# Graph passes of a four-layer graph network: TensorE takes the gathered items four at a time instead of one at a time

## Chip, cores and metric

One Trainium2 chip, one core of it. The metric is the device time of one execution in microseconds (us); several executions of the kernel are timed and their median is given.

## What is computed

A graph of 6250 nodes with 128 features each and 200,000 edges, sorted by destination, passes through four layers (a graph convolution, a gated graph network, an attention layer, a message-passing network), each followed by a residual sum and a layer norm. The change touches the second layer alone, which does this twice (l = 0, 1):

```python
trans = jnp.einsum('nh,tdh->tnd', h, edge_W[l])      # a table: 8 edge types x nodes x 128
msgs = trans[edge_type, src]                          # one row of it for every edge
agg = jax.ops.segment_sum(msgs, dst, num_segments=num_nodes)
h = _gru_cell(agg, h, gru_wih[l], gru_whh[l], gru_bih[l], gru_bhh[l])
h = jax.nn.relu(h)
```

## The kernel before

The kernel is written engine by engine, with semaphores set by hand; each stage is a block that all engines enter and leave together. `aggregate` (L880) is the stage that sums messages over edges. It is built four times: for what is left over of the convolution and of the attention layer (`rest`, two slots), for the message-passing network (`attr=True`, four slots), and for the two passes of the gated graph network, which have neither and `sl=2 * SL`, that is eight slots (L1752). The profile calls both of these passes ggnn_edges.

The edges stand in 112 groups of 1792 (14 columns of 128). An **item** is one group together with the window of 128 destination nodes into which its edges fall; a pass has 112 items, which are worked through in 14 **turns** of eight, one slot for each item of a turn. The work on one item runs over four engines:

- GpSimd (L978 to L987) waits until the slot's row numbers are there (`picked`) and the slot's last item has been added (`added`), then issues 14 indirect DMAs, one per column, each of which fetches 128 rows of the table into `G[:, s, c, :]`. They count up the slot's own semaphore `gathered[s]`.
- VectorE builds the item's one-hot matrices with two instructions (`one_hot`, L1013 to L1025). There are two buffers for them, `OH[:, s % 2]`, so the one-hots of item s + 2 can't be written before item s is multiplied.
- TensorE (L1086 to L1098) waits for the gather (L1091), the one-hots (L1092) and the sum two items back (L1095), then issues 14 matmuls into one of two PSUM areas `wp[s % 2]`, and counts up `product`.
- VectorE waits for `product`, adds the area to `acc` (L1053), and copies the row numbers of the item that will use this slot next into `rid` (`pick`, L1056). Its order for each s is: one-hots of s + 1, sum of s, pick for s (L1045 to L1056).

The turns are split over seven **chunks** of 896 nodes (`chunk`, L1058 and L1100). After the last turn of a chunk TensorE, VectorE and ScalarE do the chunk's own work: the gated unit (L1490 to L1517) and, in the first pass, the next table (L1350). GpSimd's loop knows nothing of chunks; it runs ahead as far as slots are free. A pass ends when its last chunk is done, and the next stage begins behind a barrier: in the second pass VectorE clears `acc` and picks eight times before GpSimd may start.

```python
for s in range(sl):                                         # TensorE, one turn
    k = i * sl + s
    pe.wait_ge(gathered[s], i * 16 * GC + 16 * GC)
    pe.wait_ge(oh_ready, k + 1)
    pe.wait_ge(added, k + sl - 1)
    for c in range(GC):
        mm = pe.matmul(wp[s % 2], G[:, s, c, :], OH[:, s % 2, c, :], start=c == 0, stop=c == GC - 1)
    mm.then_inc(product, 1)
```

That is TensorE's loop as it stands for these two passes. What the other engines wait for is not touched.

Of the kernel before, what the change touches and what calls it, by code (L numbers as in the profile page):

```python
# [45 lines left out]
GC = 14  # L46
# [65 lines left out]
def build(nc, x, xT, src, dst, edge_type, edge_weight, edge_attr, wpack, mats, rowpack, colpack, out):  # L112
# [30 lines left out]
    def sems(prefix, names):  # L143

        made = [nc.alloc_semaphore(name=f"{prefix}_{n}") for n in names.split()]
        in_stage.extend(made)
        return made
# [8 lines left out]
    with ExitStack() as whole:  # L156
# [48 lines left out]
        def W(i, n=1):  # L205
            return wt_early[:, i * P:(i + n) * P] if i < W_HEADS else wt_late[:, (i - W_HEADS) * P:(i - W_HEADS + n) * P]
# [665 lines left out]
        def turns(eng, to, c, body):  # L872

            t0 = eng.value_load(to[0:1, ds(c, 1)], min_val=0, max_val=KCAP // SL)
            t1 = eng.value_load(to[0:1, ds(c + 1, 1)], min_val=0, max_val=KCAP // SL)
            with eng.If(t0 < t1):
                with eng.Fori(t0, t1) as i:
                    body(i)

        def aggregate(name, table, index, stage, rest=None, attr=False, sl=SL):  # L880
# [3 lines left out]
            with ExitStack() as ctx:  # L884
# [7 lines left out]
                hs = sl // 2  # L892
# [7 lines left out]
                gathered = sems(name, " ".join(f"gathered{s}" for s in range(sl)))  # L900
# [20 lines left out]
                with nc.Block() as block:  # L921
# [153 lines left out]
                    @block.tensor  # L1075
                    def _(pe):
                        def items(i):
                            def attr_product(s):
                                pe.wait_ge(attr_in[s], i * 16 + 16)
                                for q in range(GC // 2):  # L1080
                                    mm = pe.matmul(ep[:, q, :], at_[:, s, q, :], W(W_M1E, 2), start=True, stop=True)  # L1081
                                mm.then_inc(ep_ready, 1)

                            if attr:
                                attr_product(0)
                            for s in range(sl):  # L1086
                                k = i * sl + s
                                if attr and s + 1 < sl:
                                    pe.wait_ge(summed, k + 1)
                                    attr_product(s + 1)  # L1090
                                pe.wait_ge(gathered[s], i * 16 * GC + 16 * GC)  # L1091
                                pe.wait_ge(oh_ready, k + 1)  # L1092
                                if factored or attr:
                                    pe.wait_ge(rows_ready, k + 1)
# [5 lines that stand above are left out]
                        def chunk(c, end):  # L1100
                            turns(pe, to, c, items)
                            pe.wait_ge(acc_ready, c + 1)
                            end(pe, c)
                            pe.wait_ge(done, c + 1)

                        if rest:
                            for c in range(NCH):
                                chunk(c, run.tensor if c else run.tensor_front)
                            run.tensor_late(pe, NCH - 1)
                        else:  # L1110
                            with pe.Fori(0, NCH) as c:
                                chunk(c, run.tensor)
# [1282 lines left out]
```

## Time and profile before

| | us |
|---|---|
| median of 3 runs | 10789.55 |
| lowest and highest run | 10788.13, 10790.81 |
| span of the profiled execution | 10787.3 |
| first pass, first to last gather issued | 2787.30 to 4748.42 |
| second pass, first to last gather issued | 4807.28 to 6774.87 |
| GpSimd, TensorE, VectorE busy, whole span | 4871.8, 6086.2, 5239.6 |

For the profiled execution the span is the time that is known, 2.25 us under the median of the timed runs. Engines are named PE (TensorE), DVE (VectorE), ACT (ScalarE), POOL (GpSimd), SP. A busy time is the time in which the engine's own records lie; "idle before" is the engine's idle time just ahead of a group of instructions, with what ended most of it ("issue": nothing that the profile shows). Every matmul of this kind (float32) leaves two records, so an item's 14 matmuls are 28 records. In the timeline, instructions of one line that follow one another are merged into one row with their count.

### The profile page before, as it was taken

How to read it: one execution, taken by the hardware profiler on the slowest of the kernel's cores; microseconds unless marked ns; L12 is line 12 of the kernel's file. 1: busy time of each engine (PE TensorE's matmuls, PEld its weight loads, DVE VectorE, ACT ScalarE, POOL GpSimd, SP SyncE). 2: the span in 40 equal slices, each digit the busy share in tenths (PEclk: the TensorE clock that was granted, in tenths of full speed). 3: DMA queues.
4: the chain of work that ended last, by engine and by line, in shares of the span. 5: the costliest groups of instructions: out<-in, count | busy, mean ns of one | idle time of the engine just before them, and what ended most of it. 6: DMA issues, size and time to landing. Idle time of an engine off the chain costs nothing. (4 is left out here: it accounts for less than half of the span.)

```text
span 10787.3 us, 166167 instructions
## 1 busy us (share of the span) xinstructions
PE 6086.2 (56%) x60710; PEld 5248.2 (49%) x60711; DVE 5239.6 (49%) x7210; ACT 1520.2 (14%) x4256; POOL 4871.8 (45%) x5701
## 2 busy tenths in 40 slices
PE   4666659997433334443333333586999635545554
PEld 3333339995233333323333333486999634444444
DVE  7888878885211111121122222597888743323333
ACT  3666640001100000000000000132000001101101
POOL 2111110001577777757777777001000147777775
PEclk7777779998666666666666666555999867767776
DMA  1000032223222122221111111475322112222222
GB/s 46 0 0 0 0 46 83 83 83 118 79 66 66 53 66 66 66 72 53 52 52 52 52 52 52 163 292 190 112 93 92 63 54 79 79 80 79 73 79 73
DMA packets 322858, 798.38 MB, mean 74 GB/s; under 512 B 157570, under 2 KB 196012, under 8 KB 303436
## 3 DMA queue, kind: packets, MB, share of 16 engines
q1 hardware_dynamic: 147804, 423.30, 11.6%
q0 software_dynamic: 153216, 312.49, 10.2%
q10 hardware_dynamic: 21744, 61.34, 1.4%
q8 instruction: 59, 0.97, 0.0%
q14 instruction: 35, 0.29, 0.0%
HBM read 714.98 MB, written 81.79 MB: 74 GB/s over the span
## 5 line engine op out<-in xcount | busy, mean ns | idle before, releaser
L984 POOL DMA_INDIRECT ggnn_edges_G<-trans_d,ggnn_edges_rid x3136 | 2975.5, 949 | 1199.3 <-issue 955.1
L1097 PE MATMUL ggnn_edges_PS<-ggnn_edges_OH,ggnn_edges_G 128*128 128x128 f32 x6272 | 1176.8, 373 | 2317.1 <-DMA ggnn_edges_G<-trans_d,ggnn_edges_rid 2207.2
L1097 PEld LDWEIGHTS ggnn_edges_PS<-ggnn_edges_OH,ggnn_edges_G 128*128 128x128 f32 x6272 | 1136.7, 285 | 2361.7 <-issue 2360.2
L984 POOL DMA_INDIRECT mpnn_edges_G<-msg_d,mpnn_edges_rid x1568 | 1499.8, 956 | 659.5 <-issue 473.0
L1053 DVE TENSOR_TENSOR acc<-acc,ggnn_edges_PS 128x128 f32 x224 | 64.6, 288 | 2510.7 <-PE ggnn_edges_PS L1097 2510.7
L1081 PE MATMUL mpnn_edges_PS<-wt_late,mpnn_edges_at 128*128 128x256 f32 x1568 | 545.3, 522 | 682.1 <-DVE mpnn_edges_G L1040 339.9
L620 ACT ACTIVATE prep_OJF<-prep_OJ,prep_fld 128x98 bf16<-128x98 bf16 x3136 | 848.9, 362 | 555.0 <-DVE prep_OJ L676 555.0
L1081 PEld LDWEIGHTS mpnn_edges_PS<-wt_late,mpnn_edges_at 128*128 128x128 f32 x1568 | 414.8, 272 | 794.1 <-DVE mpnn_edges_G L1040 361.1
L826 PE MATMUL prep_PS<-prep_OJF,prep_OHr 128*128 128x490 bf16 x1582 | 580.7, 549 | 211.5 <-DVE prep_OHr L705 211.5
L1040 DVE TENSOR_TENSOR mpnn_edges_G<-mpnn_edges_G,mpnn_edges_PS 128x1792 f32<-128x1792 f32 x112 | 226.3, 2020 | 878.9 <-DMA mpnn_edges_G<-msg_d,mpnn_edges_rid 702.0
L1018 DVE SCALAR_TENSOR_TENSOR ggnn_edges_OH<-dstI,ggnn_edges_itm,ggnn_edges_PS 128x896 f32<-128x896 f32 x448 | 491.6, 1144 | 228.7 <-issue 164.1
L1298 PE MATMUL gcn_GP<-gcn_hd,gcn_msg 128*128 128x128 f32 x4802 | 580.2, 278 | 0.0
L1298 PE MATMUL heads_GP<-heads_hd,heads_msg 128*128 128x128 f32 x4802 | 578.6, 278 | 0.0
L1097 PE MATMUL mpnn_edges_PS<-mpnn_edges_OH,mpnn_edges_G 128*128 128x128 f32 x3136 | 416.2, 297 | 244.3 <-ACT mpnn_edges_G L961 244.3
L1298 PEld LDWEIGHTS gcn_GP<-gcn_hd,gcn_msg 128*128 128x128 f32 x4802 | 553.3, 193 | 0.0
L1298 PEld LDWEIGHTS heads_GP<-heads_hd,heads_msg 128*128 128x128 f32 x4802 | 551.6, 192 | 0.1
L1097 PEld LDWEIGHTS mpnn_edges_PS<-mpnn_edges_OH,mpnn_edges_G 128*128 128x128 f32 x3136 | 410.7, 212 | 254.2 <-issue 249.5
L1499 ACT ACTIVATE ggnn_edges_OH<-ggnn_edges_PS,bcol 128x896 f32<-128x896 f32 x14 | 14.1, 1007 | 3653.1 <-PE ggnn_edges_PS L1493 3653.1
L984 POOL DMA_INDIRECT gcn_edges_G<-gcn_d,gcn_edges_rid x28 | 29.3, 1045 | 1078.9 <-DVE gcn_edges_rid L1002 1070.6
L593 POOL COPY prep_dg<-dstI 128x14 int32 x112 | 28.6, 256 | 1074.9 <-PE prep_PS L835 587.0
L984 POOL DMA_INDIRECT gat_edges_G<-heads_d,gat_edges_rid x28 | 29.7, 1061 | 1020.4 <-DVE gat_edges_rid L1002 1012.1
L826 PEld LDWEIGHTS prep_PS<-prep_OJF,prep_OHr 128*128 128x128 bf16 x1582 | 204.9, 136 | 545.8 <-issue 347.1
(454 smaller groups left out, 10933.6 us busy)
## 6 DMA issues: line engine op xcount, KB each, us to landing
ba_rows<-slot_d SPq DMA_DIRECT2D x49, 3136.0 KB, 11.4
HB<-slot_d SPq DMA_DIRECT2D x49, 1568.0 KB, 6.3
heads_rows<-slot_d SPq DMA_DIRECT2D x49, 1568.0 KB, 6.3
ggnn_edges_G<-trans_d,ggnn_edges_rid POOLq DMA_INDIRECT x3136, 2.5
mpnn_edges_at<-in_edge_attr SPq DMA_DIRECT2D x112, 448.0 KB, 3.6
trans_d<-gcn_edges_tb ACTq DMA_DIRECT2D x49, 512.0 KB, 2.7
trans_d<-ggnn_edges_tb ACTq DMA_DIRECT2D x49, 512.0 KB, 3.0
mpnn_edges_G<-msg_d,mpnn_edges_rid POOLq DMA_INDIRECT x1568, 2.5
```

The lines of the kernel that those rows point to most:

```text
L593: nc.gpsimd.tensor_copy(dg[:], dstI[:, ds(g * GC, GC)])
L620: ins = act.activation(OJF[:, par, c, f, :], OJ[:, par, c, :], ACT.Copy, scale=fld[:, par, f, c:c + 1])
L826: mm = pe.matmul(placed[par], OHr[:, par, c, :], OJF[:, par, c].rearrange("p f b -> p (f b)"), start=c == 0, stop=c == GC - 1)
L984: pool.indirect_dma_start(G[:, s, c, :], None, table, bass.IndirectOffsetOnAxis(ap=rid[:, s, c:c + 1].bitcast(U32), axis=0)).then_inc(gath ...
L1018: oh = V.scalar_tensor_tensor(out=OH[:, s % 2, :, a * HP:(a + 1) * HP], in0=over(dst_of[:, ds(g[s] * GC, GC)], HP), scalar=itm[:, s, 0:1], ...
L1040: V.tensor_tensor(out=ga, in0=ga, in1=ep, op=ALU.add).then_inc(summed, 1)
L1053: V.tensor_tensor(out=acc[:, ds(col, P)], in0=acc[:, ds(col, P)], in1=wp[s % 2], op=ALU.add).then_inc(added, 1)
L1081: mm = pe.matmul(ep[:, q, :], at_[:, s, q, :], W(W_M1E, 2), start=True, stop=True)
L1097: mm = pe.matmul(wp[s % 2], G[:, s, c, :], OH[:, s % 2, c, :], start=c == 0, stop=c == GC - 1)
L1298: mm = pe.matmul(accp, msg[:, par, b, :], hd[:, par, b, :], start=j == 0, stop=j == NT - 1)
L1499: act.activation(rg, gp[0], ACT.Sigmoid, bias=bcol[:, rz:rz + 1]).then_inc(gates, 1)
```

## The change

At the first and at the fifth slot of a turn, TensorE now waits for the gathers of four slots; at the other six slots it waits for none. `hs` is half the number of slots (L892), four in these two passes. The other three uses of `aggregate` keep their wait.

```diff
@@ -1088,7 +1088,11 @@
                                 if attr and s + 1 < sl:
                                     pe.wait_ge(summed, k + 1)
                                     attr_product(s + 1)
-                                pe.wait_ge(gathered[s], i * 16 * GC + 16 * GC)
+                                if rest or attr:
+                                    pe.wait_ge(gathered[s], i * 16 * GC + 16 * GC)
+                                elif s % hs == 0:
+                                    for later in range(s, s + hs):
+                                        pe.wait_ge(gathered[later], i * 16 * GC + 16 * GC)
                                 pe.wait_ge(oh_ready, k + 1)
                                 if factored or attr:
                                     pe.wait_ge(rows_ready, k + 1)
```

No instruction that computes or moves data changes its place. What changes is which of TensorE's instructions carry a wait for a gather. Semaphores are printed by the name that their number had first in the program: setup_x_in, setup_src_in, setup_dst_in, setup_typ_in, setup_wgt_in, setup_w_in, setup_small_in and setup_iotas stand here for `gathered[0]` to `gathered[7]`, h_taken for `oh_ready`, setup_stored for `added`. TensorE before, in a turn of the first pass, the first two slots, the fifth and the last two:

```order
L1092 ISA [waits setup_x_in]
L1095 REGISTER_ALU [waits h_taken]
L1097 MATMUL ggnn0_edges_PS<-ggnn0_edges_OH,ggnn0_edges_G 128x128 [waits setup_stored]
L1097 MATMUL ggnn0_edges_PS<-ggnn0_edges_OH,ggnn0_edges_G 128x128 x13
L1092 REGISTER_ALU [waits setup_src_in]
...
L1092 REGISTER_ALU [waits setup_wgt_in]
...
L1095 REGISTER_ALU [waits h_taken,setup_small_in]
...
L1095 REGISTER_ALU [waits h_taken,setup_iotas]
```

And now, the same places (the lines have moved down by four):

```order
L1096 ISA [waits setup_dst_in,setup_typ_in,setup_src_in,setup_x_in]
L1099 REGISTER_ALU [waits h_taken]
L1101 MATMUL ggnn0_edges_PS<-ggnn0_edges_OH,ggnn0_edges_G 128x128 [waits setup_stored]
L1101 MATMUL ggnn0_edges_PS<-ggnn0_edges_OH,ggnn0_edges_G 128x128 x13
L1096 REGISTER_ALU
...
L1096 REGISTER_ALU [waits setup_small_in,setup_iotas,setup_w_in,setup_wgt_in]
...
L1099 REGISTER_ALU [waits h_taken]
```

The eight waits for gathers now stand in two places, four ahead of the first slot and four ahead of the fifth; the waits for the one-hots and for the sums stand at every slot as before.

## Rows read from the trace of the kernel before

**Rows 1.** The page, costliest groups: gathers, products and sums of both passes.
```profile
L984 POOL DMA_INDIRECT ggnn_edges_G<-trans_d,ggnn_edges_rid x3136 | 2975.5, 949 | 1199.3 <-issue 955.1
L1097 PE MATMUL ggnn_edges_PS<-ggnn_edges_OH,ggnn_edges_G 128*128 128x128 f32 x6272 | 1176.8, 373 | 2317.1 <-DMA ggnn_edges_G<-trans_d,ggnn_edges_rid 2207.2
...
L1053 DVE TENSOR_TENSOR acc<-acc,ggnn_edges_PS 128x128 f32 x224 | 64.6, 288 | 2510.7 <-PE ggnn_edges_PS L1097 2510.7
```

**Rows 2.** Waits of POOL: who waited for what, us in total, times, longest.
```profile
POOL ggnn_edges_G L984 <- issue: 955.1, 3134, 0.3
...
POOL ggnn_edges_G L984 <- DVE ggnn_edges_rid L1002: 244.2, 2, 186.2
```

**Rows 3.** Timeline of POOL: start, us, instruction, idle before; each pass's first and last gather.
```profile
2787.30 0.94 POOL L984 DMA_INDIRECT ggnn_edges_G<-trans_d,ggnn_edges_rid  x1 [186.25 <-DVE ggnn_edges_rid L1002]
...
4748.42 0.94 POOL L984 DMA_INDIRECT ggnn_edges_G<-trans_d,ggnn_edges_rid  x1 [0.30 <-issue]
4807.28 0.94 POOL L984 DMA_INDIRECT ggnn_edges_G<-trans_d,ggnn_edges_rid  x1 [57.91 <-DVE ggnn_edges_rid L1002]
...
6774.87 0.94 POOL L984 DMA_INDIRECT ggnn_edges_G<-trans_d,ggnn_edges_rid  x1 [0.30 <-issue]
6830.12 0.18 POOL L1780 IOTA real<- 128x49 f32 x1 [54.31 <-ACTq L1777]
```

**Rows 4.** Timeline of PE, the first pass's last items and last chunk.
```profile
4751.30 5.03 PE L1097 MATMUL ggnn_edges_PS<-ggnn_edges_OH,ggnn_edges_G 128*128 128x128 f32 x28 [12.41 <-DMA ggnn_edges_G<-trans_d,ggnn_edges_rid]
4758.47 1.01 PE L1490 MATMUL ggnn_edges_PS<-acc,wt_early 128*128 x2 [2.14 <-DVEq L1062]
...
4766.84 0.92 PE L1493 MATMUL ggnn_edges_PS<-HB,wt_early 128*128 x2
```

**Rows 5.** Timeline of DVE, the first pass's last sum.
```profile
4756.56 0.29 DVE L1053 TENSOR_TENSOR acc<-acc,ggnn_edges_PS 128x128 f32 x1 [16.43 <-PE ggnn_edges_PS L1097]
```

**Rows 6.** Timeline of PE, after a chunk's end inside the second pass: three items waiting.
```profile
6635.60 4.96 PE L1097 MATMUL ggnn_edges_PS<-ggnn_edges_OH,ggnn_edges_G 128*128 128x128 f32 x28 [12.30 <-DMA ggnn_edges_G<-trans_d,ggnn_edges_rid]
...
6688.62 8.85 PE L1097 MATMUL ggnn_edges_PS<-ggnn_edges_OH,ggnn_edges_G 128*128 128x128 f32 x56 [7.17 <-DVE ggnn_edges_OH L1018]
6698.62 3.39 PE L1097 MATMUL ggnn_edges_PS<-ggnn_edges_OH,ggnn_edges_G 128*128 128x128 f32 x28 [1.15 <-DVE ggnn_edges_OH L1018]
```

**Rows 7.** Timeline of DVE, the same stretch.
```profile
6694.58 0.29 DVE L1053 TENSOR_TENSOR acc<-acc,ggnn_edges_PS 128x128 f32 x1 [3.98 <-PE ggnn_edges_PS L1097]
...
6696.28 2.21 DVE L1018 SCALAR_TENSOR_TENSOR ggnn_edges_OH<-dstI,ggnn_edges_itm,ggnn_edges_PS 128x896 f32<-128x896 f32 x2 [0.68 <-issue]
6698.41 0.28 DVE L1053 TENSOR_TENSOR acc<-acc,ggnn_edges_PS 128x128 f32 x1
...
6699.39 2.20 DVE L1018 SCALAR_TENSOR_TENSOR ggnn_edges_OH<-dstI,ggnn_edges_itm,ggnn_edges_PS 128x896 f32<-128x896 f32 x2 [0.62 <-issue]
6702.23 0.29 DVE L1053 TENSOR_TENSOR acc<-acc,ggnn_edges_PS 128x128 f32 x1 [0.64 <-PE ggnn_edges_PS L1097]
```

**Rows 8.** Timeline of PE, the second pass's last items and last chunk.
```profile
6725.10 6.23 PE L1097 MATMUL ggnn_edges_PS<-ggnn_edges_OH,ggnn_edges_G 128*128 128x128 f32 x28 [12.62 <-DMA ggnn_edges_G<-trans_d,ggnn_edges_rid]
...
6777.75 5.54 PE L1097 MATMUL ggnn_edges_PS<-ggnn_edges_OH,ggnn_edges_G 128*128 128x128 f32 x28 [11.90 <-DMA ggnn_edges_G<-trans_d,ggnn_edges_rid]
6785.43 1.61 PE L1490 MATMUL ggnn_edges_PS<-acc,wt_early 128*128 x2 [2.14 <-DVEq L1062]
...
6795.49 0.92 PE L1493 MATMUL ggnn_edges_PS<-HB,wt_early 128*128 x2
```

**Rows 9.** Timeline of DVE, the second pass's last sum.
```profile
6783.52 0.29 DVE L1053 TENSOR_TENSOR acc<-acc,ggnn_edges_PS 128x128 f32 x1 [16.42 <-PE ggnn_edges_PS L1097]
```

**Rows 10.** Windows: stretch, its length, busy us of PE, PEld, DVE, ACT, POOL, granted clock, DMA.
```profile
4751.00:4754.00 3.00, 2.70 (x12) 2.71 (x13) 0.00 (x0) 0.00 (x0) 0.00 (x0) 0.50 0.00 0
4755.00:4757.00 2.00, 1.33 (x12) 1.14 (x11) 0.29 (x1) 0.00 (x0) 0.00 (x0) 1.00 0.00 0
...
6695.00:6702.00 7.00, 5.85 (x51) 5.48 (x49) 4.87 (x7) 0.00 (x0) 5.48 (x6) 1.00 0.20 56
```

## The prediction

> **What bounds the kernel now.** I read the page's costliest groups first, since they tell which engine the two passes belong to. GpSimd's 3136 gathers (14 for each of 224 items) are busy for 2975.5 us, and of their 1199.3 us of idle time 955.1 us are put down to nothing but issue; TensorE's products for the same items are busy for 1176.8 us and idle for 2317.1 us, nearly all of it until a gather lands; the sums on VectorE wait for TensorE [rows 1]. So the chain runs from GpSimd to TensorE to VectorE. The question is whether it ever runs back. The waits of GpSimd answer that: over both passes it waited for something other than its own issue twice, 244.2 us together, both times for the row numbers in `rid` [rows 2], and the timeline shows these to be the first gather of either pass [rows 3]. In between, no gather ever waited for a free slot, the chunk ends included.
>
> So a pass is a straight line of gathers with a tail. From the first to the last gather of the first pass it is 4748.42 - 2787.30 = 1961.1 us, of the second 6774.87 - 4807.28 = 1967.6 us, for 1567 gathers each 1.25 to 1.26 us apiece [rows 3]. An item thus takes 14 x 1.25 = 17.5 us of GpSimd, while TensorE needs 1176.8 / 224 = 5.25 us for it [rows 1]. Behind the last gather comes the tail: the last item's product, its sum, the chunk's work, the barrier, and the next stage's start. It takes 57.91 us of GpSimd's idle time after the first pass and 54.31 us after the second [rows 3], and nothing else of the program runs beside it. In the tail alone TensorE is on the path.
>
> **The change, part by part.**
>
> *Inside a pass: nothing.* The first of four items now waits 3 x 17.5 = 52 us longer for TensorE, and behind it in TensorE's queue wait the other three and, at a chunk's end, the chunk's work. For the sums wait VectorE and, through `picked` and `added`, GpSimd and SP's small loads. GpSimd's next need of such a slot, though, comes only after it has filled the other four, 4 x 17.5 = 70 us after the last of these four was gathered. Four items in one go take about 17 us (below), so 53 us of cover are left. The tightest place is a chunk's end. From the last item's start to the next item's start TensorE was away for 6688.62 - 6635.60 = 53.0 us there [rows 6]; with some 11 us more that is 64 us. The first four items of the next turn are gathered after 70 us, so TensorE is then waiting for them again, and their sums end at about 70 + 17 = 87 us. GpSimd needs the first of those slots after 8 x 17.5 = 140 us. I cost all of this at 0; without that cover every us beyond 140 would be a us lost at each of twelve chunk ends.
>
> *TensorE's faster products inside a pass: nothing either.* An item on its own begins at a granted clock of 0.50 (the 1.2 GHz level) and ends at 1.00 (2.4 GHz) [rows 10] and takes 5.03 to 6.23 us [rows 4, 8]; items that follow at once take 3.1 to 3.4 us [rows 6]. TensorE will be busy for less, beside gathers that take as long as before.
>
> The Trainium skill, "TensorE: Matmul & The Clock Gate", section "HAM oscillation — how this bites in real kernels", says that a TensorE that keeps idling for its data falls back to half clock each time, and advises to put its work together. The rows agree as to the clock, the product after a wait starting at 0.50 [rows 10]; by that advice alone TensorE would save some 300 us (worked out under the rivals), but the sum goes by who waits, and it gets none of it.
>
> *The tail of each pass: four items instead of one.* Before, when the last gather lands, TensorE owes one item: from its start to its sum's start 4756.56 - 4751.30 = 5.26 us and 6783.52 - 6777.75 = 5.77 us [rows 4, 5, 8, 9]. Now it owes four. The trace has nearly the same thing already: after a chunk's end three items lie ready, with one-hots for two, as they will now. There the sums of the three start at 6694.58, 6698.41 and 6702.23 [rows 7]. The third product did not follow the second at once; it waited 1.15 us for one-hots that VectorE could write only after the first sum (2.21 us of one-hots, begun 1.70 us after that sum) [rows 6, 7]. The fourth item's one-hots were ready at 6699.39 + 2.20 = 6701.59 [rows 7], before the third product's end at 6698.62 + 3.39 = 6702.01 [rows 6], so a fourth item follows at once. It then costs what the second of the pair did: the pair took 8.85 us, the first ended 0.23 us (as in rows 4 and 5: 5.26 less 5.03) before its sum at 6694.58, so after 5.73 us, which leaves 3.1 us [rows 6, 7]. Fourth sum: 6702.23 + 3.1 = 6705.4, that is 10.8 us after the first. At the last slot no further one-hots stand before the sum. Two passes: **+21.6 us**.
>
> *Given back in the tail.* The chunk's work begins with the gated unit's 12 matmuls. In the first pass TensorE had reached the upper level, and they took 4766.84 + 0.92 - 4758.47 = 9.29 us [rows 4]; in the second they began at the lower one and took 6795.49 + 0.92 - 6785.43 = 10.98 us [rows 8]. After 16 us of work with one gap of about 1 us, TensorE should be at the upper level both times: **-1.7 us** in the second pass.
>
> Sum: 21.6 - 1.7 = +19.9 us on the profiled span of 10787.3, so 10807.2. The median of the runs is 2.25 us above that span: **10809.5 us**, 0.18% more.
>
> Bounds of the one price that the trace shows only in part, the run of four. Below: no wait for one-hots and every later item at 3.1 us, 9.4 us per pass, with the gated unit gaining 1.7 us in both passes: 18.8 - 3.4 = +15.4. Above: the clock does not rise in the run and every item takes the longest lone item's 6.23 us [rows 8]: 4 x 6.23 + 0.23 - 5.26 = 19.9 us and 19.4 us, together +39. I stay near the lower end, because the run after the chunk's end had 1.00 over its last 7 us, its gap included [rows 10].
>
> **The rivals.**
>
> - *TensorE's time counts after all (faster).* 224 products alone cost 1176.8 us [rows 1]; in 56 runs of four, each about 5.7 + 3.1 + 3.4 + 3.1 = 15.3 us, they cost 857 us. If TensorE set the pace the kernel would end 320 us sooner, near 10470. For it speaks only that TensorE waits 2207.2 us in front of its matmuls. Against it: what it waits for is GpSimd, and GpSimd waits for nobody [rows 2]. 3 in 100, taken together with any smaller gain, such as the few gathers that are slow at chunk ends becoming quicker.
> - *The clock does not hold in the run of four (slower).* Its place is the two tails, its price the upper bound above, up to +39 us, 10828. It decides if the gap for the one-hots, or the run's lighter load, takes TensorE back to 1.2 GHz; from the second slow item on, each adds about 3 us, so one per pass already brings the sum to +26 us. Against it stands the 1.00 through just such a gap [rows 10]. 7 in 100.
> - *GpSimd runs out of slots at chunk ends (slower).* Its point is worked out above: the first sum after a chunk's end later than 140 us after the last gather. I find about 76 us. 3 in 100; each us beyond is paid twelve times.
> - *The change does not show at all.* If the last items' products were hidden in the tail, nothing would change: 10789.5. Against it: the matmuls of the chunk follow the last sum by 1.91 us [rows 4, 5], and GpSimd sits idle until the next stage [rows 3]. 4 in 100. That the waits sit as the diff says is seen in the order of TensorE's instructions.
>
> **How the numbers follow.** The forecast, +15 to +25 us, has the remaining 83 in 100. A measurement of this kernel tells a change from none at about 0.2%, here 21.6 us, and my sum lies just below. The lone item before varies between 5.0 and 6.2 us [rows 4, 8] and the gated unit by 1.7 us, with where the clock's steps fall; I split the forecast 59 below and 24 above that bound. Same: 59 + 4 = 0.63. Slower: 24 + 7 + 3 = 0.34. Faster: 0.03. The range: the forecast's own +15 to +25 is 10804.5 to 10814.5; it takes in part of the case in which one slow item per pass is added (+26) and a margin for a smaller tail, and reaches from 10802 to 10819.
>
> **What would show it.** Right: GpSimd's waits in the two passes still two, its span from first to last gather still 1961 and 1968 us, its idle time behind the last gather about 68.7 and 63.4 us; the last four items of each pass in one run of some 16 us with a gap of about 1 us ahead of the third; TensorE's products near 860 us, its granted clock in the passes lower or not much higher, since most of the time it idles. Wrong: gathers that wait for `rid` or a sum inside a pass, a gather period other than 1.25 us, or a tail that did not grow by some 10 us.

## The result and the profile after

| | before | after |
|---|---|---|
| median of 19 runs, us | 10789.06 | 10809.58 |
| lowest and highest run | 10785.11, 10792.84 | 10801.10, 10815.85 |
| span of the profiled execution | 10787.3 | 10807.8 |

The ratio is 1.0019, with a 95% interval of 1.0012 to 1.0026: 20.5 us slower, where 10809.5 us, 20 us slower, had been forecast.

The page of the kernel after has these for the lines of [rows 1] (L1101 is the old L1097):

```profile
L984 POOL DMA_INDIRECT ggnn_edges_G<-trans_d,ggnn_edges_rid x3136 | 2977.2, 949 | 1211.3 <-issue 948.1
L1101 PE MATMUL ggnn_edges_PS<-ggnn_edges_OH,ggnn_edges_G 128*128 128x128 f32 x6272 | 847.1, 303 | 2672.7 <-DMA ggnn_edges_G<-trans_d,ggnn_edges_rid 2604.8
...
L1053 DVE TENSOR_TENSOR acc<-acc,ggnn_edges_PS 128x128 f32 x224 | 64.1, 286 | 2595.1 <-PE ggnn_edges_PS L1101 2595.1
```

A gather is as long as it was, 949 ns. TensorE's products now cost 847.1 us instead of 1176.8, and the 330 us saved stand as waiting: its idle time ahead of these products rose by 355.6 us, and the kernel became longer, not shorter. A busy time that falls by more than a quarter on an engine that waits was worth nothing here.

The waits of GpSimd, as in [rows 2], with the first step after the second pass:

```profile
POOL ggnn_edges_G L984 <- issue: 948.1, 3111, 0.3
...
POOL ggnn_edges_G L984 <- DVE ggnn_edges_rid L1002: 263.2, 25, 187.0
...
POOL real L1784 <- ACTq L1781: 63.1, 1, 63.1
```

The second line has 25 waits where it had two, but 187.0 us is the start of the first pass and 69.2 us that of the second (next fence); the other 23 share 7.0 us, 0.3 us each, which is the gap that stands between any two gathers. They are gaps that happened to end near a copy, not waits. So inside a pass GpSimd still waits for nobody. TensorE, for its part, waits for gathers ahead of each of its 56 runs of four, those behind a chunk's end included:

```profile
PE ggnn_edges_PS L1101 <- DMA ggnn_edges_G<-trans_d,ggnn_edges_rid: 2604.8, 56, 86.2
```

The first sum of a turn comes 77.6 to 81.0 us after the last gather of the turn before it, in all 26 places inside the passes, where the prediction had 76 us and GpSimd needs it after 140. GpSimd's timeline, as in [rows 3]:

```profile
4747.52 0.94 POOL L984 DMA_INDIRECT ggnn_edges_G<-trans_d,ggnn_edges_rid  x1 [0.31 <-issue]
4817.66 0.94 POOL L984 DMA_INDIRECT ggnn_edges_G<-trans_d,ggnn_edges_rid  x1 [69.20 <-DVE ggnn_edges_rid L1002]
```

With the first gather at 2785.8 and the last at 6786.36, the stretches compare like this:

| stretch, us | before | after | difference |
|---|---|---|---|
| up to the first gather | 2787.3 | 2785.8 | -1.5 |
| first pass, first to last gather | 1961.1 | 1961.7 | +0.6 |
| idle behind it | 57.9 | 69.2 | +11.3 |
| second pass, first to last gather | 1967.6 | 1968.7 | +1.1 |
| idle behind it | 54.3 | 63.1 | +8.8 |
| the rest | | | +0.2 |

20.1 of 20.5 us lie in the two stretches of idle time. The rest is small only in sum: from GpSimd's first step behind the second pass to the message-passing network's first gather this pair differs by +2.5 us, and in that network's gathers, first to last, by -2.3 us, though the change touches neither. TensorE at the end of the first pass and of the second, as in [rows 4] and [rows 8]:

```profile
4750.60 8.49 PE L1101 MATMUL ggnn_edges_PS<-ggnn_edges_OH,ggnn_edges_G 128*128 128x128 f32 x56 [53.09 <-DMA ggnn_edges_G<-trans_d,ggnn_edges_rid]
4760.35 6.51 PE L1101 MATMUL ggnn_edges_PS<-ggnn_edges_OH,ggnn_edges_G 128*128 128x128 f32 x56 [1.26 <-DVE ggnn_edges_OH L1018]
4769.00 1.01 PE L1494 MATMUL ggnn_edges_PS<-acc,wt_early 128*128 x2 [2.14 <-DVEq L1062]
...
4777.36 0.92 PE L1497 MATMUL ggnn_edges_PS<-HB,wt_early 128*128 x2
...
6789.44 7.97 PE L1101 MATMUL ggnn_edges_PS<-ggnn_edges_OH,ggnn_edges_G 128*128 128x128 f32 x56 [53.57 <-DMA ggnn_edges_G<-trans_d,ggnn_edges_rid]
6798.68 6.51 PE L1101 MATMUL ggnn_edges_PS<-ggnn_edges_OH,ggnn_edges_G 128*128 128x128 f32 x56 [1.27 <-DVE ggnn_edges_OH L1018]
6807.32 1.01 PE L1494 MATMUL ggnn_edges_PS<-acc,wt_early 128*128 x2 [2.13 <-DVEq L1062]
...
6815.69 0.92 PE L1497 MATMUL ggnn_edges_PS<-HB,wt_early 128*128 x2
```

and VectorE at the end of the first pass, as in [rows 5] and [rows 7]:

```profile
4756.19 0.29 DVE L1053 TENSOR_TENSOR acc<-acc,ggnn_edges_PS 128x128 f32 x1 [54.55 <-PE ggnn_edges_PS L1101]
...
4758.01 2.21 DVE L1018 SCALAR_TENSOR_TENSOR ggnn_edges_OH<-dstI,ggnn_edges_itm,ggnn_edges_PS 128x896 f32<-128x896 f32 x2 [0.68 <-issue]
4760.14 0.28 DVE L1053 TENSOR_TENSOR acc<-acc,ggnn_edges_PS 128x128 f32 x1
...
4763.96 0.29 DVE L1053 TENSOR_TENSOR acc<-acc,ggnn_edges_PS 128x128 f32 x1 [0.74 <-PE ggnn_edges_PS L1101]
...
4767.09 0.29 DVE L1053 TENSOR_TENSOR acc<-acc,ggnn_edges_PS 128x128 f32 x1 [2.11 <-PE ggnn_edges_PS L1101]
```

Two items, a gap of 1.26 us for the one-hots, two items: the last sum starts 4767.09 - 4756.19 = 10.90 us after the first (10.8 us had been worked out from the three waiting items of before). The gated unit's 12 matmuls took 4777.36 + 0.92 - 4769.00 = 9.28 us and 6815.69 + 0.92 - 6807.32 = 9.29 us, against 9.29 and 10.98 us before.

### The profile page after: what moved, and what is told of

The parts are those of the page before. It is cut to its first block and busy times, and to the rows that moved or that the text cites. A ratio compares the mean times of both kernels' runs of the same rounds, so it can differ in the third digit from the quotient of the medians.

```text
span 10807.8 us, 166223 instructions
## 1 busy us (share of the span) xinstructions
PE 5747.7 (53%) x60710; PEld 4932.8 (46%) x60711; DVE 5228.9 (48%) x7210; ACT 1520.3 (14%) x4256; POOL 4875.7 (45%) x5701
## 5 line engine op out<-in xcount | busy, mean ns | idle before, releaser
L1101 PE MATMUL ggnn_edges_PS<-ggnn_edges_OH,ggnn_edges_G 128*128 128x128 f32 x6272 | 847.1, 303 | 2672.7 <-DMA ggnn_edges_G<-trans_d,ggnn_edges_rid 2604.8
L1101 PEld LDWEIGHTS ggnn_edges_PS<-ggnn_edges_OH,ggnn_edges_G 128*128 128x128 f32 x6272 | 826.3, 218 | 2698.1 <-issue 2698.1
L1101 PE MATMUL mpnn_edges_PS<-mpnn_edges_OH,mpnn_edges_G 128*128 128x128 f32 x3136 | 414.8, 295 | 245.9 <-ACT mpnn_edges_G L961 245.9
L1101 PEld LDWEIGHTS mpnn_edges_PS<-mpnn_edges_OH,mpnn_edges_G 128*128 128x128 f32 x3136 | 409.0, 211 | 255.6 <-issue 251.1
L1290 PE MATMUL gcn_GP<-gcn_H,gcn_hsT 128*128 128x128 bf16 x7203 | 435.9, 219 | 44.2 <-DVE gcn_hsT L1217 40.9
```

Source lines behind the costliest of these rows:

```text
L1290: mm = pe.matmul(odd if b == 12 else gp[par][:, b], hsT[:, par, b, :], H3[:, a, j * P:(j + 1) * P], start=a == 0, stop=a == 2)
```

## Experiments

Theory A is the one of the prediction: GpSimd's gathers set the pace inside a pass and cover whatever TensorE does there; only what TensorE still owes when the last gather has landed costs time. Its rival, theory B, has the cost arise wherever an item is held back, through gathers or slots that are disturbed. Runs are compared with runs of the kernel before on the same chip; its median was 10793.5 us beside the first four experiments and 10797.5 us beside the last three, so that the expected times, which start from 10789 us, have to be read as differences. The idle time in front of the second pass's first gather is quoted from each trace, since it shows one tail by itself.

**Two at a time.**

```diff
-                                elif s % hs == 0:
-                                    for later in range(s, s + hs):
+                                elif s % 2 == 0:
+                                    for later in range(s, s + 2):
```

> TensorE waits for two gathered items at every second slot and multiplies them in one run. Theory A (all of the cost lies behind the last gather of each pass): the last pair's second product follows the first at once and its sum comes 3.1 us later, so 2 x 3.1 = +6 us, up to 1.7 us less per pass where the gated unit then begins at the upper clock: 10793 to 10796 us, the gather period unchanged. Theory B (the cost comes with every item that is held back, wherever it stands in the pass: half of the items here, three quarters of them in the change): two thirds of the change's +20.5 us, 10803 us.

10802.3 us, ratio 1.0010 (1.0001 to 1.0019), +8.8 us. GpSimd, start of the second pass:

```profile
4812.81 0.94 POOL L984 DMA_INDIRECT ggnn_edges_G<-trans_d,ggnn_edges_rid  x1 [64.07 <-DVE ggnn_edges_rid L1002]
```

The time itself is theory B's 10803 and not theory A's 10793 to 10796; the difference, 8.8 us, lies between A's 3 to 6 (2 x 3.1 less up to 2 x 1.7) and B's 14. In its trace the second sum follows the first by 3.12 and 3.13 us, as expected, and the passes last 1960.8 and 1968.6 us from first to last gather, 0.3 us less and 1.0 us more than before. The idle times grew by 6.2 and 2.7 us. The surplus over 6 us is not the pair's: the last pair's first product in the first pass took 6.3 us here against the 5.03 us of the lone product before, and the gated unit 10.98 us in both passes against 9.29 and 10.98. By the clock alone 8.8 us with an interval from about 1 to 20 us tells little between 6 and 14; the trace does, since all of it lies behind the last gathers.

**All eight at a time.**

```diff
-                                elif s % hs == 0:
-                                    for later in range(s, s + hs):
+                                elif s == 0:
+                                    for later in range(sl):
```

> TensorE waits for all eight items of a turn. Theory A says that the change costs nothing inside a pass only because four slots are being filled meanwhile; with eight there are none left. At each of the 26 turn ends inside the passes GpSimd must then wait for the landing of the last gather (2.9 us), the first product (5 to 6 us), its sum and the row numbers for the slot (1.1 us), some 9 to 10 us in place of a gather's 0.3 us gap: +235 us. The tails hold eight items, the last sum 6 x 3.83 + 3.1 = 26 us after the first: +52 us. Sum about 11075 us, between 11050 and 11100. Theory B (held back items cost by their number, seven eighths of them here): 10813 us, GpSimd without waits inside a pass.

11089.71 us, ratio 1.0275 (1.0259 to 1.0291), +296 us. Waits of GpSimd, and its timeline at the end of the first turn:

```profile
POOL ggnn_edges_G L984 <- issue: 947.1, 3108, 0.3
POOL ggnn_edges_G L984 <- DVE ggnn_edges_rid L1002: 521.3, 28, 185.9
```

```profile
2926.31 0.94 POOL L984 DMA_INDIRECT ggnn_edges_G<-trans_d,ggnn_edges_rid  x1 [0.30 <-issue]
2937.47 0.94 POOL L984 DMA_INDIRECT ggnn_edges_G<-trans_d,ggnn_edges_rid  x1 [10.21 <-DVE ggnn_edges_rid L1002]
```

Now there are 28 waits and they are real ones: 185.9 us at the first pass's start, 84.3 us at the second's, and 251.1 us for the 26 turn ends inside the passes, 9.7 us each. The two tails are 26.4 and 25.9 us longer than before. Sum: 251.1 less the 26 ordinary gaps of 0.3 us, plus 52.3, is 296 us, which is what the clock shows; the 287 expected (235 + 52) were short by 0.3 us per turn end. This is the kernel in which the cover is gone, and the same holding back that was free inside a pass with four costs 9.4 us more at each turn end with eight. TensorE's products are cheapest here, 792.6 us.

**The last chunk item by item, and the last chunk alone four at a time.** Two complementary halves of the change. TensorE's loop over chunks ends one chunk early, and the last chunk (the last turn of a pass) is written out behind it with a step of its own:

```diff
-                                elif s % hs == 0:
-                                    for later in range(s, s + hs):
+                                elif s % step[0] == 0:
+                                    for later in range(s, s + step[0]):
...
-                            with pe.Fori(0, NCH) as c:
+                            with pe.Fori(0, NCH if attr else NCH - 1) as c:
                                 chunk(c, run.tensor)
+                            if not attr:
+                                step[0] = 1
+                                chunk(NCH - 1, run.tensor)
```

The first begins with a step of 4 and has 1 at the end, as shown; the second begins with 1 and has 4 at the end.

> As the change in six of seven chunks of each pass, but in the last chunk (one turn of 14) TensorE waits item by item as before. Theory A: nothing of the cost is left, 10789 us, at most 2 us off, and the stretch between the last gather of the first pass and the first of the second is back at 58 us of idle time. Theory B: 13 of 14 turns are still grouped, so 13/14 of the cost, 10808 us.

10787.89 us, ratio 0.9994 (0.9985 to 1.0003), -5.6 us, more than the 2 us that had been allowed for, with an interval that takes in no change. GpSimd, start of the second pass:

```profile
4813.88 0.94 POOL L984 DMA_INDIRECT ggnn_edges_G<-trans_d,ggnn_edges_rid  x1 [60.48 <-DVE ggnn_edges_rid L1002]
```

> The other half: item by item in six of seven chunks, four at a time in the last chunk of each pass alone. Theory A: all of the cost, 10808 to 10811 us, with TensorE's products nearly as long in sum as before the change (about 1150 us). Theory B: 1/14 of the cost, 10791 us.

10806.48 us, ratio 1.0010 (1.0001 to 1.0019), +13 us.

```profile
4818.55 0.94 POOL L984 DMA_INDIRECT ggnn_edges_G<-trans_d,ggnn_edges_rid  x1 [69.11 <-DVE ggnn_edges_rid L1002]
```

With 13 of 14 turns grouped, the cost is gone although TensorE's products fell to 860.0 us; with one turn of 14 grouped, they are at 1158.8 us and the cost is there. The 60.48 us of the first half are 2.6 us above before, because its single last product took 6.20 us and the gated unit 10.98; its other tail was 3.6 us shorter than before. The second half has 69.1 and 62.2 us of idle time, within a us of the whole change (69.2 and 63.1). By the clock it came out at +13 us against the change's +20.5, with intervals that overlap; the traces of the two agree better than their medians. Both halves thus came out some 6 to 9 us lower against the kernel before than expected; no run tells whether that is more than noise. Theory B, which had 10808 for the first half and 10791 for the second, falls with this pair and with the eight at a time.

**The cleared sums behind the first picks.** Here the waits for gathers are those of the kernel before; the question is whether the rest of the stretch between two passes is worth as much as its products.

```diff
-                            V.memset(acc[:], 0.0).then_inc(chain, 1)
                             first = 2
-                        dve.wait_ge(chain, first)
+                        dve.wait_ge(chain, 1)
...
                         for s in range(sl):
                             pick(s)
+                        if not rest:
+                            V.memset(acc[:], 0.0).then_inc(chain, 1)
+                            dve.wait_ge(chain, first)
```

> Waits for gathers as in the kernel before; VectorE picks the row numbers first and clears acc after that, in the three passes that clear it (both GGNN passes and the message-passing one). Theory A (between two passes, from the last gather to the next first one, every us is a us of the kernel): the clearing takes 5.4 us, but the table of row numbers lands only 2.7 us before its end, so the first gather of each of the three passes starts 2.7 us sooner, 8 us in all; idle time before the second pass's first gather 55.2 us instead of 57.9. Theory B (the engines wait for the cleared sums anyway and the gain comes back as a wait): no change.

10788.92 us, ratio 0.9992 (0.9983 to 1.0001), -8.6 us. The idle time in front of the second pass is 57.37 us, where 55.2 had been expected, but its first product happened to take longer by 0.84 us and the gated unit by 1.7 us. What the edit touches is the stretch from VectorE's first instruction of the stage to the first gather, 4807.28 - 4798.48 = 8.80 us in the kernel before [rows 3], and 6.08 us here (the first row is of the kernel before):

```profile
4798.48 0.29 DVE L992 COPY ggnn_edges_PS<-iota_row 128x128 f32<-128x128 f32 x1 [5.66 <-PEq L154]
...
4799.98 0.29 DVE L992 COPY ggnn_edges_PS<-iota_row 128x128 f32<-128x128 f32 x1 [5.66 <-PEq L154]
...
4806.06 0.94 POOL L984 DMA_INDIRECT ggnn_edges_G<-trans_d,ggnn_edges_rid  x1 [57.37 <-DVE ggnn_edges_rid L1001]
```

That is 2.72 us less; in the other two passes it is 2.0 and 2.7 us less, 7.5 us together. The interval of the time still takes in no change; the rows do show one. They also show that GpSimd doesn't wait for all eight picks, as the description of the kernel before has it: its first gather there starts at 4807.28, ahead of VectorE's third pick at 4807.73.

**The row numbers in two loads as well.**

```diff
...
-                        sp.dma_start(idx[:], index).then_inc(idx_in, 16)
...
+                        if not rest:
+                            sp.dma_start(nxt[:].rearrange("a k f -> a (k f)"), first_items).then_inc(nxt_in, 16)
+                            sp.dma_start(idx[:, 0:sl * GC], index[:, 0:sl * GC]).then_inc(idx_in, 16)
+                            sp.dma_start(idx[:, sl * GC:], index[:, sl * GC:]).then_inc(idx_late, 16)
...
+                            dve.wait_ge(chain, first)
+                            dve.wait_ge(idx_late, 16)
```

The cleared sums stay behind the first picks, and VectorE waits for `idx_late` behind them.

> As the last one, and the row numbers that the first turn can need (its first 8 or 4 groups) are loaded by a small DMA of their own, behind the item list, the rest by a second one for which VectorE waits after the first picks. Theory A: the first gather of each of the three passes starts 4 to 5 us sooner than in the kernel before, 12 to 15 us in all (ratio 0.9987); idle time before the second pass's first gather about 53.5 us. Theory B: no change.

10786.46 us, ratio 0.9989 (0.9980 to 0.9998), -11.0 us, the one version whose interval lies wholly on the faster side of the kernel before.

```profile
4799.99 0.30 DVE L1000 COPY ggnn_edges_PS<-iota_row 128x128 f32<-128x128 f32 x1 [5.66 <-PEq L154]
...
4803.87 0.94 POOL L992 DMA_INDIRECT ggnn_edges_G<-trans_d,ggnn_edges_rid  x1 [54.35 <-DVE ggnn_edges_rid L1009]
```

3.88 us from the stage's first instruction to the first gather, 4.9 us less than before; 4.9 and 4.8 us in the other two passes, 14.6 us together, where the median shows 11 (an interval from about 2 to 22 us). The idle time of 54.35 us in front of the second pass is 0.9 us above the 53.5 expected, with the gated unit at 10.97 us against 9.29 before. The profiled executions agree less well with the medians: their spans are 10788.4 us (cleared sums) and 10784.8 us (both edits) against 10787.3 before, and from first to last gather the three passes are 2.0, 0.8 and 2.7 us longer with the first edit, 2.1, 0.7 and 4.5 us with both. So theory B, the gain coming back inside the passes, is not ruled out for a part of it.

**The pick behind the next one-hots.** The change, with VectorE copying the row numbers of item s only after the one-hots of item s + 2; the order holds for all four uses of `aggregate`.

```diff
                                     one_hot(s + 1)
                                     own_part(s + 1)
+                                if s:
+                                    passed(dve, tick)
+                                    pick(s - 1)
...
                                                 op=ALU.add).then_inc(added, 1)
-                                passed(dve, tick)
-                                pick(s)
+                            passed(dve, tick)
+                            pick(sl - 1)
```

> As the change (four at a time), but VectorE copies the row numbers of item s only after the one-hots of item s + 2, so that these begin 0.85 us sooner behind the sum. If the one-hots are what holds up the third product of a run, its gap shrinks from 1.26 us to about 0.4 us and the last sum of each pass comes 0.85 us sooner, 15.6 us behind the start of the run in place of 16.5 us where the first product takes as long; the time 1.7 us under the change's, too little to tell by the clock. If something else holds it up (its PSUM area or the sum two items back), the gap stays 1.26 us.

10837.2 us, ratio 1.0038 (1.0024 to 1.0053), +40 us, where 1.7 us less than the change had been expected. In the tail it did what was expected. TensorE and VectorE, end of the first pass:

```profile
4752.69 7.89 PE L1104 MATMUL ggnn_edges_PS<-ggnn_edges_OH,ggnn_edges_G 128*128 128x128 f32 x56 [54.57 <-DMA ggnn_edges_G<-trans_d,ggnn_edges_rid]
4761.00 6.51 PE L1104 MATMUL ggnn_edges_PS<-ggnn_edges_OH,ggnn_edges_G 128*128 128x128 f32 x56 [0.42 <-DVE ggnn_edges_OH L1018]
```

```profile
4757.68 0.29 DVE L1056 TENSOR_TENSOR acc<-acc,ggnn_edges_PS 128x128 f32 x1 [56.19 <-PE ggnn_edges_PS L1104]
4758.66 2.21 DVE L1018 SCALAR_TENSOR_TENSOR ggnn_edges_OH<-dstI,ggnn_edges_itm,ggnn_edges_PS 128x896 f32<-128x896 f32 x2 [0.70 <-issue]
...
4767.74 0.29 DVE L1056 TENSOR_TENSOR acc<-acc,ggnn_edges_PS 128x128 f32 x1 [2.11 <-PE ggnn_edges_PS L1104]
```

The gap ahead of the third product shrank from 1.26 to 0.42 us, and the last sum comes 10.06 us after the first in place of 10.90. So the one-hots are what holds the third product in the change. The time went the other way in a place that I had not costed: the message-passing network's gathers, first to last, took 2008.9 us where the change has 1981.9. That pass has four slots, and there a copy of row numbers that comes later reaches GpSimd (the first row is of the change, the second of this kernel):

```profile
POOL mpnn_edges_G L984 <- DVE mpnn_edges_rid L1002: 184.0, 23, 174.7
POOL mpnn_edges_G L984 <- DVE mpnn_edges_rid L1002: 205.2, 9, 174.1
```

174.7 and 174.1 us are the start of the pass. The rest is 9 us in 22 entries in the change, and 31 us in 8 here, of which six are 4.4 to 5.7 us long and stand at the six chunk ends inside the pass. The lesson of the eight at a time appears again: a wait on VectorE's side is free as long as the slots cover it, and with four slots they didn't.

## Why the prediction was right

- **GpSimd bounds the passes, and the change costs nothing inside them.** Shown: first to last gather 1961.7 and 1968.7 us, 0.6 and 1.1 us more than before; the cover's end lies where the step put it, between four and eight items held back.
- **TensorE's faster products are worth nothing.** Shown: 330 us less of them in the change, with the time 20.5 us up, and 384 us less with eight at a time, with the time 296 us up. The advice of the Trainium skill, "TensorE: Matmul & The Clock Gate", section "HAM oscillation — how this bites in real kernels", to put TensorE's work together did make its products cheaper here (1176.8 to 847.1 us), and the saving had no bearing on the time.
- **Four items in each tail instead of one, +10.8 us.** Measured: 10.90 us between first and last sum. It was right because the trace of before already held a run of waiting items behind each chunk's end (three, once four), with nearly the same gap ahead of the third (1.15 us, against 1.26).
- **The gated unit's 1.7 us back in the second pass.** In this pair of profiled executions it came exactly so (10.98 to 9.29 us). But the step said that TensorE should be at the upper level both times, and that is too much. Over the chunk ends inside the passes of the change, the gated unit began at full clock in 6 of 12 and took about 10.9 us in the other 6, behind the same runs of four. Of the tails at the ends of the passes, two in each of the nine traces, those behind a run of four or eight items were slow in 2 of 8, those behind one or two items in 8 of 10. By these counts a tail gains about 0.55 x 1.7 = 0.9 us in the mean, and the two together 1.9 us. The size of the term is near that; that it fell on the second pass alone, and in full, is luck of this pair.
- **The first product's length** was taken as equal before and after. Behind a wait it varies between 4.7 and 6.3 us from item to item, so each tail can come out up to 1.6 us longer or shorter for that alone. In this pair the first sum came 0.33 us later after the run's start in the first pass (5.59 against 5.26 us) and 0.69 us sooner in the second (5.08 against 5.77 us). Whether this and the gated unit make up the spread of the runs is not shown, since each kernel has one trace.
- **The idle times** behind the last gathers had been put at 68.7 and 63.4 us; they are 69.2 and 63.1 us.
- **The sum.** That 10809.5 us met the median of 10809.58 us within 0.1 us is luck: the runs of the change spread from 10801.10 to 10815.85 us, and the interval of the difference goes from 13 to 28 us.

Two sizes were missed, both small: the wait for four gathers itself (below), 0.2 us in each tail, and the number of GpSimd's waits in the list, which the prediction expected to stay at two and which rose to 25 without any of the 23 being a wait.

## What to carry to other kernels

Ask first which engine's waits never run back to it; grouping, batching or speeding up the work of any other engine was here worth only what it changed behind the last piece of the bounding engine's work, and holding work back lengthened exactly that. Count the slots on the same occasion: inside a pass, holding back half of them was free and holding back all of them cost 9.4 us at each turn end. And look for the price of a new pattern in the old trace: here the catch-up behind a chunk's end ran it already.

## What I had not expected of the hardware

With a wait for more gathers the first product started later, though all but the last item's had long landed: at the ends of the passes it was, from the start of the last gather to the start of the product, 2.88 us in both passes of the kernel before, 2.95 and 2.96 us with two waits, 3.08 us in the change and 3.1 to 3.2 us with eight. With one wait it was once 3.02 us, so 0.1 to 0.2 us is as much as can be said, and what causes it is not shown.

The granted clock can fall right behind a run. At a chunk's end inside the second pass of the change TensorE had worked from 5380.81 on with one gap of 1.26 us; windows over the run's later part, the gated unit's start and its end:

```profile
5386.00:5399.00 13.00, 10.41 (x90) 10.03 (x88) 6.10 (x12) 0.00 (x0) 9.78 (x11) 0.99 0.20 52
5400.00:5403.00 3.00, 3.00 (x5) 1.36 (x6) 0.00 (x0) 0.00 (x0) 2.08 (x4) 0.50 0.27 44
5404.00:5412.00 8.00, 6.79 (x19) 3.09 (x17) 0.00 (x0) 1.18 (x2) 6.05 (x7) 1.00 0.18 49
```

The clock was at 2.4 GHz during the run's later part, at 1.2 GHz for the first of the gated unit's matmuls, behind a pause of 2.15 us for the chunk's hand-over, and at 2.4 GHz again after them:

```profile
5399.81 1.81 PE L1494 MATMUL ggnn_edges_PS<-acc,wt_early 128*128 x2 [2.15 <-DVEq L1062]
...
5409.87 0.92 PE L1497 MATMUL ggnn_edges_PS<-HB,wt_early 128*128 x2
```

At the end of the second pass nearly the same pause, 2.13 us behind a run of four, left it at full clock. The traces show what goes with the one and the other: how long the run's first product took, which begins at 1.2 GHz and ends at 2.4 [rows 10]; the later the clock rises in it, the longer it is. Over the 14 chunk ends of the change, the gated unit took 9.3 us in the eight where the run's first sum came 5.08 to 5.79 us after the run's start, and 10.9 to 11.0 us in the six where it came after 5.99 to 6.51 us. In the kernel before, with runs of one, it took 9.3 us in five ends (5.03 to 5.26 us) and 10.9 to 11.0 us in nine (5.43 to 6.53 us). With two at a time it was slow in all 14, and with eight the order is turned round: slow in the three ends with 4.99 to 5.25 us, quick in the eleven with 5.92 to 6.51 us. So neither the pause nor the number of items in the run is enough to tell, and the moment at which the clock rose counts. What sets that moment, and why the order turns round, is not shown.
